# Stores ahead of loads, a chunk in other PSUM banks, and low halves on GpSimd in the first part of a fused attention and expert kernel

## The diff under test

SyncE: store_pair stands ahead of load_folded. Mixed group: its gate product goes into psU[1] instead of psG, and the banks psU are taken by the parity of p; the waits of gate and up follow. Low halves: for the first three batches GpSimd makes the five full groups' low halves (new semaphore s_hlo); VectorE keeps the mixed group's, and the last batch's six. Down weight pieces 4 and 5 move from step 0 to step 1 (ScalarE and VectorE), and the wait for them from the first gate product to the first down product. End of a step: TensorE's transposes of the normed rows stand before the down products of tiles 2 and 3 rather than around the last; VectorE makes shift and scale right after tile 1's addition, then x_stats, two low halves, sim_stats, an addition, two low halves, factors and first_guess, and the last addition; ScalarE's deviations move between its second and third high half.

The diff, cut to its core:

```diff
         def low_of(eng, f, p):
             if p < 0:
                 f, p = f - 1, p + 6
             if f < 0:
                 return
-            eng.wait_ge(s_mlo, 6 * f + p + 1)
+            if f < B - 1 and p != MIX:
+                eng.wait_ge(s_hlo, 5 * f + full(p) + 1)
+            else:
+                eng.wait_ge(s_mlo, f + 1 if f < B - 1 else B - 1 + p + 1)
...
         @block.sync
+                if h % 2 == 0 and h >= 2:
+                    store_pair(h // 2 - 1)
                 if h + 1 < H:
                     load_folded(h + 1)
-                if h % 2 == 0 and h >= 2:
-                    store_pair(h // 2 - 1)
...
         @block.gpsimd
+            def hidden(f, p):
+                j = full(p)
+                pool.wait_ge(s_hhi, 6 * f + p + 1)
+                nc.gpsimd.tensor_tensor(hT[:, j, 1, :], sg[p % 3][:, :], hT[:, j, 0, :], ALU.subtract).then_inc(s_hlo, 1)
...
             last.then_inc(s_mix, 1)
+            for f in range(B - 1):
+                for p in range(6):
+                    if p != MIX:
+                        hidden(f, p)
...
         @block.scalar
-                nc.scalar.activation(sg[p % 3][q, :], psG[q, :], ACT.Silu, scale=1.0 / SC).then_inc(s_silu, 1)
+                nc.scalar.activation(sg[p % 3][q, :], (psU[p % 2] if p == MIX else psG)[q, :], ACT.Silu, scale=1.0 / SC).then_inc(s_silu, 1)
...
+                if b == 1:
+                    piece(4)
                 hidden(f, 0)
+                if b == 1:
+                    piece(5)
...
-                if b == 0:
-                    piece(4)
...
-                if b == 0:
-                    piece(5)
...
                 normed(b)
-                if more:
-                    deviations(b + 1)
                 for n in range(NT):
                     high(b, n)
+                    if more and n == 1:
+                        deviations(b + 1)
...
         @block.vector
                 hidden(f, 0)
                 folded_low(h)
+                if b == 1:
+                    low_piece(4)
                 probed(b, 2)
+                if b == 1:
+                    low_piece(5)
                 hidden(f, 1)
-                hidden_low(f, 0)
...
                 probed(b, 3)
+                hidden_low(f, MIX)
                 hidden(f, 2)
-                hidden_low(f, 1)
...
-                hidden_low(f, 2)
-                if b == 0:
-                    low_piece(4)
...
-                hidden_low(f, 3)
...
-                hidden_low(f, 4)
...
-                    if n == 1:
-                        hidden_low(f, 5)
...
-                if b == 0:
-                    low_piece(5)
+                take(f, 1)
+                v.wait_ge(s_std, b + 1)
+                nc.vector.reciprocal(rstd2[:, :], std2[:, :])
+                v.drain()
+                nc.vector.scalar_tensor_tensor(shift2[:, :], mv2[:, :, 0], -1.0, rstd2[:, :], ALU.mult,
+                                               ALU.mult).then_inc(s_rstd, 1)
                 if b + 1 < B:
                     v.wait_ge(s_x, 16 * (b + 1))
                     x_stats(b + 1)
-                take(f, 1)
-                v.wait_ge(s_std, b + 1)
-                nc.vector.reciprocal(rstd2[:, :], std2[:, :])
-                v.drain()
-                nc.vector.scalar_tensor_tensor(shift2[:, :], mv2[:, :, 0], -1.0, rstd2[:, :], ALU.mult,
-                                               ALU.mult).then_inc(s_rstd, 1)
+                low(b, 0)
+                low(b, 1)
                 if b + 1 < B:
                     sim_stats(b + 1)
                 take(f, 2)
+                low(b, 2)
+                low(b, 3)
                 if b + 1 < B:
                     factors(b + 1)
                     first_guess(b + 1)
-                for n in range(NT):
-                    low(b, n)
-                    if n == 1:
-                        take(f, 3)
+                take(f, 3)
...
         @block.tensor
             def gate(f, p):
                 if f == 0 and p == 0:
-                    pe.wait_ge(s_slo, 6)
+                    pe.wait_ge(s_slo, 4)
...
-                upto(pe, s_silu, 6 * f + p)
-                if p == MIX + 1:
-                    pe.wait_ge(s_h32, 6 * f + p)
+                if p == MIX:
+                    upto(pe, s_h32, 6 * f + p - 1)
+                else:
+                    upto(pe, s_silu, 6 * f + p - (p == MIX + 1))
...
             def up(f, p):
                 j = full(p)
-                n = 5 * f + j
-                if n >= 2:
-                    pe.wait_ge(s_h32, 6 * ((n - 2) // 5) + place_of((n - 2) % 5) + 1)
+                upto(pe, s_h32, 6 * f + p - 1)
...
             def down(f, t):
+                if f == 0 and t == 0:
+                    pe.wait_ge(s_slo, 6)
...
                 down(f, 1)
-                down(f, 2)
                 normed(b, 0)
                 normed(b, 1)
-                down(f, 3)
+                down(f, 2)
                 normed(b, 2)
                 normed(b, 3)
+                down(f, 3)
```

More of the change, by code:

```diff
@@ L352, in stage_first @@
         s_sraw = [sc.sem(f"shared_raw{i}") for i in range(2)]
-        s_g, s_u, s_silu, s_h32, s_hhi, s_mlo, s_down, s_acc = (sc.sem("shared_" + n) for n in (
-            "gate", "up", "silu", "h32", "h_hi", "h_lo", "down", "acc"))
+        s_g, s_u, s_silu, s_h32, s_hhi, s_hlo, s_mlo, s_down, s_acc = (sc.sem("shared_" + n) for n in (
+            "gate", "up", "silu", "h32", "h_hi", "h_lo", "h_lo_v", "down", "acc"))
         s_sc, s_s8, s_cen, s_exp, s_iota, s_hot, s_cnt, s_place = (sc.sem("router_" + n) for n in (
@@ L669, in hidden @@
                     r = sw.REST
-                    nc.vector.scalar_tensor_tensor(sg[p % 3][0:r, :], psG[r:P, :], 1.0 / SC, sg[p % 3][0:r, :],
+                    nc.vector.scalar_tensor_tensor(sg[p % 3][0:r, :], psU[p % 2][r:P, :], 1.0 / SC, sg[p % 3][0:r, :],
                                                    ALU.mult, ALU.mult).then_inc(s_h32, 1)
@@ L674, in hidden @@
                     v.wait_ge(s_u, n + 1)
-                    nc.vector.scalar_tensor_tensor(sg[p % 3][:, :], psU[n % 2][:, :], 1.0 / SC, sg[p % 3][:, :],
+                    nc.vector.scalar_tensor_tensor(sg[p % 3][:, :], psU[p % 2][:, :], 1.0 / SC, sg[p % 3][:, :],
                                                    ALU.mult, ALU.mult).then_inc(s_h32, 1)
```

13 lines of the change are left out of this document (7 added, 6 removed).

## The computation

```python
# layer 0: an adjacency of the rows, sparse and symmetric, blended with the normed x
sim = sum over heads of Q K^T / (sqrt(d) * H)            # Q, K from ctx
mask = sim >= (153rd largest of the row)
A = sigmoid(sim) * mask;  A = (A + A^T) / 2
x = x + (1 - gamma) * layernorm(x) + gamma * A
# layer 1: mixture of experts, top 2 of 8, and a shared expert of 704 units
xf = layernorm(x)
hs = silu(xf @ sw1.T) * (xf @ sw3.T);  y = hs @ sw2.T     # shared expert
x = x + y + (the two chosen experts, weighted)
```

## The kernel as it stood

| | |
|---|---|
| median of 3 runs | 1910.81 us (1908.67 to 1918.25) |
| profiled execution | 1905.57 us |
| its span, first to last instruction | 1903.8 us |
| busy in the span: TensorE, VectorE, ScalarE, GpSimd | 1689.7, 1080.3, 695.7, 458.9 us |
| steps 0 to 3 of the first part, by the trace | from 19.0, 91.3, 178.4 and 263.9 us |
| tail of the first part | from 343.5 to about 409.7 us |

### One profiled run, no edit

One profiled execution on the slowest core, in us unless ns is written; L12 is line 12 of the kernel. 1 busy time (PEld: TensorE's weight loads), 2 busy tenths in 40 slices (PEclk: granted clock), 3 DMA queues, 4 the chain that ended last, 5 costly groups with the idle time before them and its releaser, 6 DMA issues. The chain is left out here.

```text
span 1903.8 us, 28904 instructions
## 1 busy us (share of the span) xinstructions
PE 1689.7 (89%) x10260; PEld 836.9 (44%) x10261; DVE 1080.3 (57%) x2353; ACT 695.7 (37%) x1412; POOL 458.9 (24%) x523
## 2 busy tenths in 40 slices
PE   5488778769999925999999999999879999999999
PEld 2334334336666612444444444444444444444444
DVE  6857677422222236878888887777574334334332
ACT  4323232213222314766666666666341111111000
POOL 3000000257777723323323422222100000000000
PEclk8589899879999968999999999999989999999999
DMA  6232633155555443000000100000030101000001
GB/s 193 80 119 96 194 116 119 67 184 170 176 168 172 162 168 125 12 1 23 23 2 12 34 1 1 1 2 1 3 131 22 45 1 45 23 1 1 1 33 57
DMA packets 68427, 132.61 MB, mean 70 GB/s; under 512 B 15185, under 2 KB 25809, under 8 KB 66769
## 3 DMA queue, kind: packets, MB, share of 16 engines
q1 hardware_dynamic: 52976, 80.12, 12.5%
q0 software_dynamic: 11616, 43.52, 7.0%
q10 hardware_dynamic: 3712, 7.34, 1.1%
HBM read 88.75 MB, written 42.21 MB: 69 GB/s over the span
## 5 line engine op out<-in xcount | busy, mean ns | idle before, releaser
L1892 POOL TENSOR_SCALAR p<-p,rinv 128x512 f32<-128x512 f32 x256 | 184.3, 732 | 431.8 <-DVE rinv L2105 431.8
L2035 ACT ACTIVATE p<-psS,nmx 128x512 f32<-128x512 f32 x256 | 173.5, 682 | 137.1 <-DVE nmx L2109 137.0
L2114 DVE TENSOR_TENSOR pT<-psT,pT 128x512 f16<-128x512 f32 x256 | 174.5, 682 | 49.6 <-ACT pT L2028 49.5
L1595 ACT ACTIVATE f_silu<-f_psG 128x512 f32<-128x512 f32 x64 | 38.2, 597 | 397.0 <-PE f_psU L155 397.0
L2028 ACT ACTIVATE pT<-psT 128x512 f16<-128x512 f32 x256 | 138.9, 595 | 82.4 <-PE psT L1935 79.7
L1644 DVE SCALAR_TENSOR_TENSOR f_silu<-f_psU,f_silu 128x512 f32<-128x512 f32 x64 | 44.2, 691 | 217.5 <-ACT f_silu L1595 217.5
L2109 DVE TENSOR_REDUCE nmx<-psS 128x1 f32<-128x512 f32 x256 | 163.7, 680 | 3.9 <-PE psS L1921 1.9
L1908 PE MATMUL psQK<-xT_later,wqc 128*128 128x512 f16 x384 | 96.5, 389 | 15.1 <-DVE K L2090 15.1
L1935 PE MATMUL psT<-ident,p 64*128 64x64 f32 x2048 | 91.5, 229 | 17.3 <-DVE pT L2114 17.2
L1921 PE MATMUL psS<-K,Q 64*128 64x512 f16 x768 | 105.8, 381 | 1.0 <-ACT p L2035 1.0
L153 PE MATMUL f_psG<-xT_later,f_w 128*128 128x512 f16 x256 | 97.7, 382 | 9.0 <-DVE xT_later L133 9.0
(11 more groups left out here) (312 smaller groups left out, 3582.7 us busy)
## 6 DMA issues: line engine op xcount, KB each, us to landing
e_raw<-in_w_e POOLq DMA_DIRECT2D x19, 768.0 KB, 4.9
f_raw<-in_w SPq DMA_DIRECT2D x12, 1024.0 KB, 4.8
expert_inputs<-zeros SPq DMA_DIRECT2D x8, 1280.0 KB, 6.1
e_x<-expert_inputs SPq DMA_DIRECT2D x39, 256.0 KB, 2.8
expert_outputs<-e_y SPq DMA_DIRECT2D x39, 256.0 KB, 2.1
x<-in_x SPq DMA_DIRECT2D x4, 1024.0 KB, 6.0
r_wo<-in_woT SPq DMA_DIRECT2D x16, 256.0 KB, 3.6
r_wq<-in_wq SPq DMA_DIRECT2D x16, 256.0 KB, 3.5
```

The costliest lines, as they stand in the source:

```text
L1892: nc.gpsimd.tensor_scalar(p32[n % 2][h][:, :], p32[n % 2][h][:, :], rinv[:, n % 2, h:h + 1], 1.0, ALU.mult, ALU.mult).then_inc(s_norm, 1)
L2035: nc.scalar.activation(p32[i][h][:, :], psS[h][:, :], ACT.Exp, bias=nmx[:, i, h:h + 1], accum_out=rsum[:, i, h:h + 1]).then_inc(s_exp, 1)
L2114: nc.vector.tensor_tensor(half_of(n, part, 1), turned_half(part), half_of(n, part, 0), ALU.subtract).then_inc(s_tlo, 1)
```

## Expected

VectorE's work plus its waits bound each of four steps. Gains of 14.7 (middle), 14, 13.5, 3.7 and 1.9 us (tail) made 48, less 5 gave 43: 1910.8 - 43 = 1868 us, range 1851 to 1889.

## Measured

The edit saved 2.6% of the run time.

The changed kernel took 1862.93 us (median of 4 runs, 1858.2 to 1868.14), the kernel before 1912.77 (median of 4 runs beside them, 1908.67 to 1918.25). The ratio is 0.974, with a 95% interval of 0.9714 to 0.9766: faster by 49.8 us, where 43 were forecast and 1868 us predicted.

The account below looks back on a forecast made before the run.

Parts of the forecast that it names:

- third-head term: Middle step, third folded head: ScalarE starts 3.61 us earlier with the store ahead, so VectorE's wait falls from 6.04 to 2.4.
- the middle step's terms: Third of four steps, one per batch: 4.9 + 3.1 + 3.6 + 1.15 + 3.0 - 0.4 - 0.65 = 14.7 us gained.
- The four for heads and up products: VectorE's waits in the middle step: 4.9, 3.6 and 1.15 us gained at heads, 3.1 at the up product.
- The 0.4 at the blends: New VectorE wait of 0.4 us a step, because GpSimd takes 0.5 us longer for unit 5's low half.
- The half microsecond a step for collisions: Taken off the sum for places where GpSimd's subtractions and VectorE's operations collide: half a microsecond a step.
- The second rival: GpSimd and VectorE hold each other up at all fifteen subtractions: 17 us come back, 1885 us; chance 0.09.
- A loss of 0.65 us twice and 1.0 in the last step: New end of a step: VectorE enters the next 0.65 us later; last step's router scores queue behind a down product, 1.0.
- Pieces: Two down-weight conversions move to step 1: step 0 gains 3.7 us with its shorter store wait, step 1 loses 4.8.
- Tail: After the four steps: mixed gate product no longer waits for the first silu, counts come about 1.9 us earlier.
- Rival 1: Waits replaced, not removed: TensorE's order or the DMA queue ends them as late; gain 24, 1887 us; chance 0.22.
- rival 3: Not the store but the folded query held ScalarE: gain 17, 1894 us; chance 0.04.
- rival 4: Slower: GpSimd's late low half of unit 5 delays down product, transposes and blends, 17.5 us a step, 1920 us; chance 0.03.

Follow-up runs that it names:

- the banks alone: Kernel before with one edit, the mixed group's gate product in psU and banks by the parity of the group: 1883.85 us.
- stores and banks alone: Kernel before with just two edits, SyncE's stores ahead of its loads and the mixed group in the up banks: next part starts at 363.6 us, 46.2 earlier.
- the second execution: The changed kernel as it is, run once more beside the last group of runs: 1863.17 us, ratio 0.9751.
- the banks undone: Changed kernel with the mixed group's gate product in psG again: next part starts at 387.1 us, 23.0 later.
- the last run: Changed kernel with st_k's low half first, TensorE's old order at a step's end, and unit 5's product ahead of the blends: 1853.84 us, ratio 0.9695.
- the stores alone: Kernel before with one edit, the store of a pair ahead of the loads of the next head: 1877.81 us beside 1905.21.
- the run with st_k first: Changed kernel with the smallest of a folded head's three low halves ahead of the other two: next part starts at 361.1 us, 3.0 earlier.

## Looking back

### Why the prediction was right, and where its steps missed

**The bound.** Right: the loop that VectorE closes, lengthened by what it waits for. The work of VectorE in steps 1 to 3 fell by 1.8 us by the windows, the steps by 40.4.

**Stores.** The mechanism was right; its third-head term was not. The prediction let the first head's wait fall to 0.5 us and the third's to 2.4; both came lower, 0 and 0.59. It shortened the third wait only by ScalarE's idle 3.61 us and left the rest of the chain where it stood. But the silu and the query ahead of it come from TensorE, and TensorE lost its stall in the same change: the banks alone took that wait from 6.04 to 1.30. At the heads this made the middle step's terms too small by 2.9 us (0.5, 1.8 and 0.6), of which 1.8 were left in the step. One of its signs did not come either: at the third head ScalarE's row still names the store, and the lead of 12 us that was counted for it is 7.0, so that the store came 0.36 us late.

As a sum the terms were nearly right. The four for heads and up products come to 12.75 us in the middle step, 17.65 in step 1 (2.5 and 2.4 more) and 12.2 in step 3 (3.0 less, 2.4 more), 42.6 in all, and the kernel with stores and banks alone saves 41.3. As prices of single edits they mislead: 8.5 us a step for the stores gives 25.5 in three steps, measured 30.5 alone and 17.1 when undone; 4.25 for the banks gives 12.75, or 15.25 with step 1's longer wait, measured 19.4 and 21.0. Each term was read from a trace in which the other cause was present.

**Banks.** Right: no stall at the third gate product, no cost at the fourth up product. The fourth head fell to 0.64 rather than 1.2. That the clock stays up without the stall is borne out in the changed kernel, where the middle step has 1.00 (0.98 in the second execution) and 0.93 with the banks undone. In the kernel before it isn't: with the banks alone the stall is gone and the clock is still 0.93.

**Low halves.** The 3.0 us a step less on VectorE's list were right. The 0.4 at the blends came out in its size (4.3 us of wait in three steps before, 5.5 after) but not for its reason: with the low halves back on VectorE it is 5.3, and with the banks alone 5.3 too. What the move gave back in waiting was at the heads, 1.5 to 2.2 us. The half microsecond a step for collisions was too small: 3.7 us at st_k and 0.5 elsewhere in three steps, where 1.5 was taken. Net, 9.0 - 1.2 - 1.5 = 6.3 was forecast, and undoing the edit cost 3.4. The second rival's mechanism is there, at five or so of the fifteen subtractions rather than all, so it cost a quarter of its 17 us. By the rule of the Trainium skill quoted there (SBUF — State Buffer, section "SBUF: two separate sides"), the trace agrees: 0.21 us became 1.13. What the prediction overlooked is that its list of neighbours ("most fall beside probes and blends") left out the small operation that VectorE reaches just when ScalarE's high half sets GpSimd going. Nor do all blends read one SBUF tensor: the four with the normed rows read two, which the last run shows, where they meet a subtraction.

**End of a step.** A loss of 0.65 us twice and 1.0 in the last step, and 1 us a step for TensorE's idle time and slow products, makes 5.3. Undoing the end brought 1.8 up to the router's sort, and nothing at the start of the next part. That it loses up to the sort was right; its size was not, and the single term hid two opposite ones: TensorE's order costs 4.1, the earlier shift wins 2.3. ScalarE's normalising did start within 1.5 us of the variance (219.46 against 218.14 + 0.38). The loss is in the last step, which saved 10.0 where 13.5 were named (its terms as written give 13.8), with 2.76 us idle and a down product that took 1.69 us longer.

**Pieces.** Step 0 saved 4.2 us from probe to probe against 3.7. What step 1 paid was not isolated: by the two marks it saved 12.2 to 13.9 against 14.

**Tail.** Right from the router's sort on, where 2.2 us were saved (64.6 to 62.4) against 1.9. But the sort itself comes later behind the last low half, 3.6 us against 1.7, since the last addition waits for the down product that now ends behind the transposes, and the router's scores behind that. So 0.3 is left from the low half on. VectorE's rows there:

```profile
300.26 0.69 DVE L723 SCALAR_TENSOR_TENSOR x<-f_psD,x 128x512 f32<-128x512 f32 x1 [2.19 <-PE f_psD L1151]
301.68 1.19 DVE L943 MAX8 sorted<-router_scores 128x8 f32<-128x8 f32 x16 [0.72 <-ACT router_scores L597]
...
309.68 0.29 DVE L975 COPY total<-f_psA 128x128 f32<-128x128 f32 x1 [0.63 <-PE f_psA L1215]
```

The count wait fell from 2.16 to 0.63, and 2.19 + 0.72 us stand ahead of the scores in place of 1.69. The prediction had put the scores' delay at 1.0, in step 3's term; here it is 1.9.

**The sum.** 43 forecast, 45.7 found in the first part of the two profiled executions (46.1 and 46.6 from the first probe), 49.8 by the medians. Step 0's and the middle step's terms were too small, step 3's too large, and of the 5 taken off, 3 stood for TensorE's idle time at a step's end and 1.5 for collisions; the end as a whole cost less than forecast, the collisions more: the nearness is partly luck of opposite errors. The rest of the gap to the medians lies in what varies from execution to execution, some 3 us ahead of the first probe and some 11 behind the first part, and the kernel before has one trace only. Rival 1's steps did not come, rival 3 fell with the stores alone, and rival 4 is excluded by GpSimd's rows of 1.15 to 1.23 us (one of 2.20) and by waits of 1.82 us a step at the blends, where it needs 17.5.

### What to carry to other kernels

What two edits save alone can't be added when their causes lengthen the same chain: run alone, each also removed part of the other's wait. The waits of one trace, each counted once, gave the price of both together here (42.6 us against 41.3), but not that of either. The sum of the waits on the engine that closes the loop was an upper bound here (51.5 us, of which 41.3 came off the steps), and what the two leave together is the number to look for. When work goes to GpSimd, list what VectorE runs in the microsecond right after the event that starts it, small operations first, and put those with an operand in PSUM there, as the run with st_k first did. A wait that moves from one engine's list to another's at a step's end should be costed for each engine apart, between marks that hold the same work in both kernels; here one half of the edit won half of what the other lost.

### What the hardware showed that was not expected

The length of the held VectorE operation does not matter: one of 0.21 us lasted 1.13, as long as GpSimd's instruction did, and a longer one (0.68) lost 0.5 because less of GpSimd's time was left. It works the other way too: GpSimd's 1.16 us became 2.20 behind a VectorE conversion that had begun before it. Operations with an operand in PSUM kept their length beside it (the blend of 1.41 us at 210.27 in the changed kernel ran beside the subtraction at 210.92).

An idle time of TensorE of the same length had different consequences: after 2.75 us in the middle step the down product took 3.67 us, after 2.76 us in the last step 5.36. Why, no run here tells.
